# A graph network kernel: four-slot rotation in the attention sums, later running sums, earlier fill, double counting buffers and 64-row radial products

## The diff under test

Five parts. (1) The fill of the two sorted tables is made on GpSimd and its stores run during counting and are awaited before placing; the weights are loaded from ScalarE's queue in the first stage and scaled after counting. (2) Counting has two one-hot buffers for each key; for the src key edges are sorted by tile only, so its low one-hot is a constant, and the rank compares tiles. (3) In the edge layers the two running sums of slot j-1 come one or two operations later in VectorE's work on slot j. (4) The radial product of the attention layer uses 64 rows a matmul in place of 128 and tells VectorE in two steps. (5) The attention sums rotate over four slots, with looser waits; ScalarE's queue stores every half's running sum in order, and the node stage gathers the last row block of each tile with indirect DMAs, as the other layers do. `turns`, `past` and `Turn` are the helpers that the edge layers already use.

```diff
--- before.py
+++ after.py
             sp.dma_start(vec3[:, :, :], d.vec3).then_inc(sem["vec3_in"], 16)
-            sp.wait_ge(sem["filled"], 5)
-            stores = 0
-            for k, table in enumerate((d.sorted_s, d.sorted_d)):
-                view = table.rearrange("(a p r) w -> a p (r w)", a=8, p=P)
-                for a in range(8):
-                    sp.dma_start(view[a], fill[k][:, :, :].rearrange("p r w -> p (r w)")).then_inc(sem["stored"], 16)
-                    stores += 1
             sp.wait_ge(sem["rows_made"], 4)
             for k in range(2):
-                sp.dma_start(d.keyrow[k].rearrange("(r x) -> r x", x=512), krow[k][:, :]).then_inc(sem["stored"], 16)
-                sp.dma_start(d.hirow[k].rearrange("(r x) -> r x", x=512), hrow[k][:, :]).then_inc(sem["stored"], 16)
-                stores += 2
-            sp.wait_ge(sem["stored"], 16 * stores)
+                sp.dma_start(d.keyrow[k].rearrange("(r x) -> r x", x=512), krow[k][:, :]).then_inc(s.rows_stored, 16)
+                sp.dma_start(d.hirow[k].rearrange("(r x) -> r x", x=512), hrow[k][:, :]).then_inc(s.rows_stored, 16)
+            sp.wait_ge(s.rows_stored, 64)
         @block.gpsimd
         def _(pool):
             pool.iota(diff[:, :], [[1, P]], base=0, channel_multiplier=-1).then_inc(sem["iota_done"], 1)
             pool.iota(lane[:, :], [[1, P]], base=0, channel_multiplier=0).then_inc(sem["iota_done"], 1)
             pool.iota(part[:, :], [[0, 1]], base=0, channel_multiplier=1).then_inc(sem["iota_done"], 1)
+            for k in range(2):
+                pool.memset(s.fill[k][:, :, :], 1.0).then_inc(sem["filled"], 1)
+            pool.wait_ge(sem["filled"], 2)
+            pool.memset(s.fill[0][:, :, 1], 0.0).then_inc(sem["filled"], 1)
+            pool.memset(s.fill[1][:, :, 1], 0.0).then_inc(sem["filled"], 1)
+            pool.memset(s.fill[1][:, :, 30], 0.0).then_inc(sem["filled"], 1)
         @block.scalar
         def _(act):
             act.wait_ge(sem["squared"], 1)
             act.activation(norm[:, :], norm2[:, :], ACT.Sqrt).then_inc(sem["rooted"], 1)
+            load_weights(act, d, s, w)
         @block.vector
         def _(dve):
             made = Steps(dve, sem["made"])
-            for k in range(2):
-                dve.memset(fill[k][:, :, :], 1.0).then_inc(sem["filled"], 1)
-            dve.wait_ge(sem["filled"], 2)
-            dve.memset(fill[0][:, :, 1], 0.0).then_inc(sem["filled"], 1)
-            dve.memset(fill[1][:, :, 1], 0.0).then_inc(sem["filled"], 1)
-            dve.memset(fill[1][:, :, 30], 0.0).then_inc(sem["filled"], 1)
             dve.memset(s.ones[:, :], 1.0).then_inc(sem["consts_in"], 1)
...
+
     cols = bass.ds(turn * OCT, OCT)
     a = dve.tensor_tensor(hot_hi[:, :, :], spread(s.hi[k][:, cols], 2, HI), spread(s.lane[:, 0:HI], 1, OCT),
                           ALU.is_equal)
+    if k == 0:
+        return (a,)
     b = dve.tensor_tensor(hot_lo[:, :, :], spread(s.lo[k][:, cols], 2, P), spread(s.lane[:, :], 1, OCT),
                           ALU.is_equal)
     return a, b
-def count_nodes(nc, s):
+def count_nodes(nc, d, s):
...
+        @block.sync
+        def _(sp):
+            for k, table in enumerate((d.sorted_s, d.sorted_d)):
+                view = table.rearrange("(a p r) w -> a p (r w)", a=8, p=P)
+                for a in range(8):
+                    sp.dma_start(view[a], s.fill[k][:, :, :].rearrange("p r w -> p (r w)")).then_inc(s.fill_stored, 16)
+
         @block.gpsimd
         def _(pool):
             pool.iota(nums_i[:, :], [[1, HALVES + 2]], base=0, channel_multiplier=0).then_inc(sem["nums"], 1)
         @block.tensor
         def _(pe):
-            pe.wait_ge(sem["zeroed"], 1)
+            pe.wait_ge(sem["zeroed"], 2)
             for k in range(2):
                 pe.matmul(table[k], zero[:, 0:HI], zero[:, :], start=True, stop=False, skip_group_check=True)
-            with pe.Fori(0, TURNS) as t:
-                for k in range(2):
-                    pe.wait_ge(sem[f"hot{k}"], (t + 1) * 2)
-                    for c in range(OCT):
-                        mm = pe.matmul(table[k], hot_hi[k][:, c, :], hot_lo[k][:, c, :], start=False, stop=False,
-                                       skip_group_check=True)
-                    mm.then_inc(sem[f"used{k}"], 1)
+            with pe.Fori(0, TURNS // 2) as t:
+                for u in range(2):
+                    for k in range(2):
+                        pe.wait_ge(sem[f"hot{k}"], (2 * t + u + 1) * (1, 2)[k])
+                        for c in range(OCT):
+                            mm = pe.matmul(table[k], hot_hi[k][u][:, c, :], hot_lo[k][u * k][:, c, :], start=False,
+                                           stop=False, skip_group_check=True)
+                        mm.then_inc(sem[f"used{k}"], 1)
             pe.wait_ge(sem["dve2"], 2)
...
             dve.memset(zero[:, :], 0.0).then_inc(sem["zeroed"], 1)
-            with dve.Fori(0, TURNS) as t:
+            dve.tensor_scalar(hot_lo[0][0][:, :, :], spread(s.lane[:, :], 1, OCT), 0.0, None, ALU.is_equal
+                              ).then_inc(sem["zeroed"], 1)
+            def hots(u, t, again):
                 for k in range(2):
-                    dve.wait_ge(sem[f"used{k}"], t)
-                    for ins in onehots(dve, s, hot_hi[k], hot_lo[k], k, t):
+                    if again:
+                        dve.wait_ge(sem[f"used{k}"], 2 * t + u - 1)
+                    for ins in onehots(dve, s, hot_hi[k][u], hot_lo[k][u * k], k, 2 * t + u):
                         ins.then_inc(sem[f"hot{k}"], 1)
+
+            for u in range(2):
+                hots(u, 0, False)
+            with dve.Fori(0, TURNS // 2 - 1) as t:
+                for u in range(2):
+                    hots(u, t + 1, True)
             st = Steps(dve, sem["steps"])
             dve.wait_ge(sem["nums"], 1)
...
                         settle(sp, passed)
-                    sp.dma_start(krow[k][u][:, :], d.keyrow[k][at].partition_broadcast(P)).then_inc(sem["keys_in", k, u], 16)
+                    row_of = (d.hirow[0], d.keyrow[1])[k]
+                    sp.dma_start(krow[k][u][:, :], row_of[at].partition_broadcast(P)).then_inc(sem["keys_in", k, u], 16)
             def payload(u, t):
...
-                                pe.wait_ge(sem["hot", k, u], (t + 1) * 3)
+                                pe.wait_ge(sem["hot", k, u], (t + 1) * (2, 3)[k])
                             if c % 4 == 0:
                                 pe.wait_ge(sem[f"used_half{c // 4}", k], turn * 4)
                             pe.wait_ge(sem["count_copied", k], turn * OCT + c + 1)
-                            pe.matmul(count[k], hot_hi[k][u][:, c, :], hot_lo[k][u][:, c, :], start=False, stop=False,
+                            pe.matmul(count[k], hot_hi[k][u][:, c, :], hot_lo[k][u * k][:, c * k, :], start=False, stop=False,
                                       skip_group_check=True).then_inc(sem["count_added", k], 1)
                             pe.matmul(look[k][c // 4][:, c % 4 * P:(c % 4 + 1) * P], hot_t[k][u][:, c * P:(c + 1) * P],
...
                         for c in range(4 * half, 4 * half + 4):
-                            lo = s.lo[k][:, bass.ds(turn * OCT + c, 1)]
+                            lo = s.lo[k][:, bass.ds(turn * OCT + c, 1)] if k else 0.0
                             dve.scalar_tensor_tensor(picked[:, k, c % 4, :], s.lane[:, :], lo,
                                                      look[k][half][:, c % 4 * P:(c % 4 + 1) * P], ALU.is_equal, ALU.mult,
@@ -503,6 +511,7 @@
                         dve.tensor_scalar(pay[k][u][:, :, 31], s.key[k][:, cols], 2.0, None, ALU.add
                                           ).then_inc(sem["row_ready", k, u], 1)
+            dve.tensor_scalar(hot_lo[0][0][:, 0, :], s.lane[:, :], 0.0, None, ALU.is_equal).then_inc(sem["lane0"], 1)
             hots(0, 0)
...
         def _(pool):
+            pool.wait_ge(s.fill_stored, 16 * 16)
             with pool.Fori(0, TURNS // 2) as t:
                 for u in range(2):
...
@@ -791,29 +801,29 @@
                     hots(0, G)
                     st.wait(at1)
                     at2 = st.did(dve.tensor_tensor(sum2[:, :, :], dots[:, :, 0], dots[:, :, 1], ALU.add))
-                if cross and (j - 1).real():
-                    carry(j - 1, 0)
                 past(dve, w_made, j, 2)
                 if cross:
                     st.wait(at_dot)
                     st.did(dve.tensor_tensor(msg[h][:, :, 0:CS], w[:, :, 0:CS], xs, ALU.mult))
+                    st.did(dve.tensor_tensor(vec[:, :, :, 0:CS], wide(w[:, :, CS:2 * CS]), sc[:, :, :, 0:CS], ALU.mult))
+                    if (j - 1).real():
+                        carry(j - 1, 0)
+                    st.did(dve.tensor_tensor(vec[:, :, :, CS:CS + CV], wide(w[:, :, 128:160]), xv, ALU.mult))
                     if (j - 1).real():
                         carry(j - 1, 1)
```

(260 more changed lines are left out.)

83 lines of the change are left out of this document (11 added, 72 removed).

## What the kernel has to compute

```python
# layer 0: sums by src
w = relu(edge_attr_64 @ W_fc1) @ W_fc2            # 224 weights an edge
xs, xv = s[dst], v[dst]
tp = concat([w0 * xs, w3 * dot(xv, sh1), w1 * xs * sh1, w2 * xv, w4 * cross(xv, sh1)])   # 480
agg = segment_sum(tp, src)
# layers 1 and 3: sums by dst, 384 values, a silu in place of the relu
# layer 2: attention, by dst
msg = (s_n @ Ws_src)[src] + (s_n @ Ws_dst)[dst]   # and the same for the vectors
w1 = rbf @ W_rbf                                  # 16 -> 224, an edge: the radial product
m1 = tensor_product(msg, rsh, w1); a = logits(m1); h = value(m1, rsh)
ex = exp(a - segment_max(a, dst)[dst])
agg = segment_sum(ex * h, dst) / segment_sum(ex, dst)
```

## Baseline

| | us |
|---|---|
| median of 3 (lowest, highest) | 6104.66 (6093.04, 6111.84) |
| the profiled execution's own time, and its span | 6079.03, 6077.3 |
| PE busy (weight loads: PEld) | 4681.1 (3419.6) |
| DVE busy | 4551.3 |
| POOL busy | 3875.9 |
| ACT busy | 2665.3 |

### One profiled run, no edit

The page is one execution under the profiler, slowest core; times in us unless marked ns, Lnnn a source line. Parts: engine busy times, 40 slices in busy tenths (PEclk is TensorE's granted clock), DMA queues, the critical chain, the costliest instruction groups (busy, mean ns, idle before and its releaser), DMA issues. The chain is left out here.

```text
span 6077.3 us, 113414 instructions
## 1 busy us (share of the span) xinstructions
PE 4681.1 (77%) x25383; PEld 3419.6 (56%) x25383; DVE 4551.3 (75%) x14625; ACT 2665.3 (44%) x8541; POOL 3875.9 (64%) x3467
## 2 busy tenths in 40 slices
PE   2776666664888878888769999999999566678886
PEld 1544444442444436555458888888888455555555
DVE  5966666662888876999758777777777566689995
ACT  0021111113777754333237777777777222233332
POOL 0177777774555543777528888888887166467773
PEclk9999999999999998999879999999999655599998
DMA  4133333332555563555613332333234244345554
GB/s 193 36 95 94 93 92 89 92 94 78 146 149 147 147 133 88 148 150 150 119 56 82 84 85 83 83 85 83 83 83 84 59 94 91 78 124 150 148 150 84
DMA packets 671560, 638.50 MB, mean 105 GB/s; under 512 B 339686, under 2 KB 589574, under 8 KB 670326
## 3 DMA queue, kind: packets, MB, share of 16 engines
q1 hardware_dynamic: 517558, 407.56, 21.9%
q0 software_dynamic: 153920, 229.97, 17.7%
HBM read 387.92 MB, written 266.52 MB: 108 GB/s over the span
## 5 line engine op out<-in xcount | busy, mean ns | idle before, releaser
L653 POOL DMA_INDIRECT l_nodes<-table,l_pay x1392 | 1381.9, 993 | 812.7 <-issue 276.4
L741 PE MATMUL pair<-l_msg,l_hot 128*128 128x384 f32 (+1 forms) x2784 | 1079.8, 532 | 341.3 <-DVE l_msg L820 211.9
L677 ACT ACTIVATE l_scaled<-l_nodes,l_pay 128x160 f32<-128x160 f32 x2320 | 777.7, 415 | 753.3 <-DMA l_nodes<-table,l_pay 647.4
L1376 POOL DMA_INDIRECT att_there<-table2s,att_pay x464 | 792.0, 1707 | 267.8 <-issue 155.7
L741 PEld LDWEIGHTS pair<-l_msg,l_hot 128*128 128x128 f32 x2784 | 511.0, 193 | 750.9 <-issue 574.2
L444 PE MATMUL pair<-now,place_hot_t 26*128 26x128 f32 x1664 | 658.2, 497 | 0.0
L525 POOL DMA_INDIRECT sorted_s<-place_pay,sorted_row x416 | 416.6, 1001 | 312.5 <-issue 312.5
L424 ACT ACTIVATE now<-pair 26x128 f32<-26x128 f32 x832 | 222.1, 267 | 897.1 <-PE pair L442 896.5
L525 POOL DMA_INDIRECT sorted_d<-place_pay,sorted_row x416 | 478.2, 1150 | 126.8 <-issue 126.8
L1376 POOL DMA_INDIRECT att_here<-table2d,att_pay x464 | 452.6, 975 | 141.4 <-issue 141.4
L836 DVE SCALAR_TENSOR_TENSOR l_acc<-l_acc,keep,pair 128x384 f32<-128x384 f32 (+1 forms) x696 | 445.9, 641 | 124.5 <-PE pair L741 124.1
(11 more groups left out here) (342 smaller groups left out, 11463.7 us busy)
## 6 DMA issues: line engine op xcount, KB each, us to landing
agg<-l_acc SPq DMA_DIRECT2D x464, 192.0 KB
agg<-l_acc SPq DMA_DIRECT2D x232, 240.0 KB
krow<-keyrow SPq DMA_DIRECT2D x104, 512.0 KB, 5.9
value<-att_value SPq DMA_DIRECT2D x116, 320.0 KB
sum_value<-value SPq DMA_DIRECT2D x116, 320.0 KB
l_nodes<-table,l_pay POOLq DMA_INDIRECT x1392
sorted_s<-fill SPq DMA_DIRECT2D x8, 2001.0 KB
l_pay<-sorted_s SPq DMA_DIRECT2D x116, 138.0 KB
```

What stands on the lines that cost most here:

```text
L653: pool.indirect_dma_start(out=nodes[b][:, g, :], out_offset=None, in_=table, in_offset=bass.IndirectOffsetOnAxis(ap=pay[b][:, g, 1:2].bitc ...
L677: act.activation(scaled[j.mod(2)][:, g, i, :], nodes[b][:, g, :], ACT.Copy, scale=y).then_inc(scaled_made, 1)
L741: mm = pe.matmul(sum_ps[g // 2], hot[j.mod(2)][:, g, :], msg[j.mod(2)][:, g, :], start=(g % 2 == 0), stop=(g % 2 == 1))
L1376: pool.indirect_dma_start(out=rows[:, g, :], out_offset=None, in_=table, in_offset=bass.IndirectOffsetOnAxis(ap=pay[j.mod(4)][:, g, at:at ...
```

## Timing with the edit

New time over old: 0.938, so faster.

| | before | after |
|---|---|---|
| median (us) | 6098.85 of 4 runs | 5969.98 of 4 runs |
| lowest, highest (us) | 6082.93, 6111.84 | 5711.12, 6250.45 |
| ratio, with its 95% interval | | 0.938 [0.9332, 0.9427] |
| span of the profiled execution (us) | 6077.3 | 5726.7 |

What follows compares the result with a forecast made beforehand. Stages between barriers, each with its own limit, were taken to bound the kernel, so gains add: 60+40+90+80+155-10 = 415 us off, shaded to 400, likeliest 5705 us, range 5640 to 5800.

Steps and rivals of the forecast that it cites:

- First edge layer, forecast 90: First edge layer: later running sums hide most of VectorE's waits for TensorE's sums, 116 slots at 0.8 us, 90 us off.
- Start, forecast 60: Start: fill's stores and weights' loads run beside other work, counting begins near 30 us instead of 97, 60 us off.
- counting, forecast 40: Counting: VectorE-bound at 147 us for 52 turns; with one long one-hot gone it takes 107 us, 40 off.
- the limit of counting: Counting: after the change TensorE bounds it, at 0.129 us a matmul, 832 matmuls in 107 us.
- Placing, forecast 0: Placing: GpSimd's 832 indirect DMAs hold it and VectorE has slack, so VectorE's smaller work brings 0.
- The feared cost of the new row order: Placing: src rows in order of arrival make each of 832 DMAs 0.6 us longer, 500 us, 6190 us; slower 0.02.
- Attention layer, forecast 80: Attention layer: TensorE nearly always busy; radial product falls from 1.76 to 1.03 us a slot, 116 times 0.7, 80 us off.
- Attention sums, forecast 155: Attention sums: 4.0 us a slot falls to 2.65, the stage from 466 us to 307, 155 us off.
- the claim that the loop of waits goes: Attention sums: without the loop of waits, VectorE needs about 2.3 us and TensorE at half clock 2.5 us a slot.
- Node stage after the sums, forecast 10 back: Node stage after the attention sums: it gathers 25 blocks singly, which gives 10 us back.

## Looking back

### Why the prediction was right in sum and wrong in its terms

The forecast was 5705 us, within 5640 to 5800; the kernel took 5711 and 5729 us in the executions compared, 379 us less than before in the median, ratio 0.938 [0.9332, 0.9427]. The forecast sum was 415 us off, shaded to 400; the two profiled executions differ by 351. The main cause is VectorE: it waits less in the start (67 us gained), the first edge layer (107) and the attention sums (98), and has one long one-hot a turn less to make in counting (52). The shorter radial product of the attention layer gives 33; the node stage after the sums gives 20 back, and the rest is small. That the sum came out near is in part luck: start, counting and first edge layer gave 37 us more than forecast, attention layer and sums 104 less.

**First edge layer, forecast 90, measured 107: the mechanism holds.** VectorE waited for TensorE's segment sums ahead of each running sum, and the later places hide it. With the two running sums alone put back, the layer took 893 us in place of 780 and VectorE's wait was 119 us in place of 11. The wait had been priced at 0.8 us a slot; the layer lost 0.92 a slot in the mean, and 1.18 in its middle slots. VectorE and TensorE wait for each other in this layer, so the same wait also came back to TensorE, which stood idle for about 1.1 us a slot before and does not now:

```profile
1804.28 2.25 PE L741 MATMUL pair<-l_msg,l_hot 128*128 128x480 f32 x5 [1.14 <-DVE l_sum L782]
```

**Start, forecast 60, and counting, forecast 40: 120 together.** No run undid these two parts alone; this is read from the two traces. The start gave 67 us, with VectorE's preparation ending at 20 us and counting starting at 29 to 30. The step that failed is the limit of counting: the forecast took TensorE's 0.129 us a matmul for a floor (107 us for 832). After the change 827 matmuls were busy for 58.5 us, 0.071 each. Within a group they start every 0.107 us before the change; after it every 0.107 up to 36.6 us, where the trace's first record of the clock begins, at full, and every 0.056 from there on. TensorE had worked without a wait since 31.95 us. So the 0.129 was a time at the slow pace, although the stretch of before reads 1.00: its trace has no record of the clock there. VectorE stayed the limit, at 1.70 us a turn, and counting took 89 us. Even at the slow pace 16 matmuls back to back take 1.71 us, no more than VectorE's turn. 52 us is what remains after the scaling of the weights, some 8 us, moved behind counting.

**Placing, forecast 0, measured 3.** VectorE's smaller work brought nothing, as GpSimd's indirect DMAs set the pace. The feared cost of the new row order did not come either: a scatter of src rows took 1001 ns before and 996 after.

**Attention layer, forecast 80, measured 33: the step that failed is the granted clock.** The forecast priced the product rightly: 1.03 us in place of 1.76, and a slot at full clock takes 12.73 us in place of 13.43. The Trainium skill, TensorE: Matmul & The Clock Gate, "Why this matters for your kernels", says that matmuls of few rows run concurrently when their slices lie in distinct row groups; the trace agrees: the eight 64-row passes start in pairs, less than 0.01 us apart, and take 1.03 us. But of the 81 us that 115 slot distances would give, some 50 came back, all in slots where the granted clock was at half. Past the first three the mean slot took 13.06 us: (13.06 - 12.73) x 112 = 37 us, in 28 slots that hold such a stretch, which makes its slot 1.0 to 1.2 us longer, in one case 7.2. The first three slots, at half clock in part before the change too, gave back the other 12. The timeline of TensorE in such a slot of the changed kernel:

```profile
3165.72 0.81 PE L1539 MATMUL pair<-w_second_v,att_m_t 128*128 128x32 f32 x6
3166.46 1.71 PE L1483 MATMUL pair<-w_rbf,att_pay_t 64*128 64x224 f32 x8
3168.44 0.45 PE L1474 MATMUL pair<-ident,att_pay 128*128 128x128 f32 x1 [0.28 <-PE pair L1483]
3168.68 0.42 PE L1493 MATMUL pair<-ident,att_m 128*96 128x128 f32 x1
```

and a slot at full clock:

```profile
3610.02 1.03 PE L1483 MATMUL pair<-w_rbf,att_pay_t 64*128 64x224 f32 x8
3611.33 0.30 PE L1474 MATMUL pair<-ident,att_pay 128*128 128x128 f32 x1 [0.28 <-PE pair L1483]
3611.48 0.29 PE L1493 MATMUL pair<-ident,att_m 128*96 128x128 f32 x1
```

The idle time is the same, 0.28 us, and nothing ahead of the product waits; the instructions themselves are longer, 1.71 against 1.03 and 0.42 against 0.29. So late gathers do not make these slots long. Nor does TensorE wait more before the clock falls: in the slot's length ahead of the 25 falls in the layer's middle it was idle for 0.53 us in the mean, elsewhere for 0.67. With the 128-row product put back the granted clock was 1.00 through the layer and the layer 35 us longer. With the 64-row product done twice, as long in time as the 128-row one, the clock still fell (0.99, one slot in 8 or 9), and with a gap of 0.40 us filled by repeated transposes it still fell in 13 stretches, where two executions of the unfilled layer had 17 and 25. So what these runs show is that the half-clock stretches come with the 64-row matmuls of this product, and that neither more work in the slot nor less idle time ends them. Why is open: no run changed the rows of the slot's other matmuls.

**Attention sums, forecast 155, measured 98: the step that failed is the claim that the loop of waits goes.** The forecast took 2.65 us a slot, by the busy times of VectorE and TensorE (307 us in all, which is 159 off the 466 and not 155). It took 3.16 (367 over 116), because a new loop stood in place of the old one: a running sum goes into one of four buffers, the store of it is issued in ScalarE's next step behind an exponential that waits for VectorE, it lets go of the buffer 3.6 us after its issue in the median, and the running sum two slots later waits for that. With the store moved ahead of the exponential and nothing else, the stage took 284 us in place of 367, 2.45 us a slot, with VectorE busy for 90% of the time, and VectorE's waits ahead of its running sums fell from 108 us to 27. TensorE's granted clock rose from 0.67 to 0.92 with it, at a busy share of 66% and then 64%; it was no cause of the loss, as 106 of the 108 us end where a store has just landed. Of DMAs on GpSimd's path the Trainium skill, DMA: Bandwidth & Descriptors, "Anatomy of one DMA — SWDGE (gpsimd) path", says that most of a fixed cost of about 2 us is the receipt of the write by the target memory. The stores here leave by ScalarE's queue, and their 3.6 us include the transfer and what other loads do to it at a DMA share of 0.72; no run here splits them.

**Node stage after the sums, forecast 10 back, measured 20.** The 25 gathers took 31 us on GpSimd (4903.6 to 4934.4 us) where five loads had been issued in 3.

### What to carry to other kernels

When a loop of waits is taken out, look for the next one in the new code before trusting busy times: count, for each ring of buffers, the issue, the landing and the number of slots between, and ask which instruction the issue stands behind in its queue. When a list of waits names one engine, check it against the landings of the DMAs that release the same instruction. Price a wait between two engines that wait for each other at the slot's full difference. Before taking busy time per instruction for a floor, check the pace of the instructions against another stretch of the same shape: a clock column of 1.00 may only mean that nothing was recorded. A shorter matmul on an engine at its limit pays in full only as long as the granted clock stays where it was: read the clock row with the pace of the slots, not only the durations.

### What the runs showed of the hardware

- The granted clock fell to half within an attention layer in which TensorE was busy for 95% of the time and idle for at most 0.5 us at a stretch; with a 128-row product of the same duration it stayed at 1.00 (slots of 13.44 us), with 64-row matmuls it did not (13.47 us, and 14.9 in one slot of 8 or 9).
- In counting before the change TensorE worked for 1.03 us and stood idle for 0.39 in turn, for the whole stage, and its matmuls started every 0.107 us throughout; after the change it worked without a wait from 31.95 us on, and from 36.6 us, where the clock's first record (1.00) begins, they started every 0.056 us.
- The half clock can hold for the whole layer. In the profiled execution of the kernel with the early running sums it did, from the first slots to the last, at 22.2 us a slot in place of 12.73, with TensorE busy throughout:

```profile
3250.00:5500.00 2250.00, 2215.23 (x10250) 1943.00 (x10250) 1075.65 (x2640) 1003.80 (x3451) 764.90 (x809) 0.50 0.19 51
```

- A store of 82 KB from ScalarE's queue landed 3.6 us after its issue in the median, with the DMA engines at a share of 0.72.
- The DMA engines reached 214 GB/s at a share of 0.93 in the attention sums with the earlier store, so shares of 0.7 left room.
